# A two-layer kernel: a third matrix buffer, the experts' roots on POOL, a new order of gathers and products, and one outer product in four on DVE

## The chip, the cores and the metric

The kernel runs on one core of one Trainium2 chip. Its engines are PE (matrix products into PSUM), DVE (elementwise work and reductions), ACT (activations and copies), POOL (elementwise work, and the issue of indirect DMAs, called gathers here) and SP (issue of plain DMAs). Each engine works through its own list of instructions in order, and they meet at semaphores. The metric is device time in microseconds (us); less is better.

## The reference

Two layers over x of 16 x 256 rows by 128 columns, all in fp32. Cut to what matters:

```
xn = layernorm(x)
# layer 0
xg = xn * sigmoid(xn @ Wg.T + bg)
y  = recurrence(xg) + xg          # per channel, a linear state of 16: a convolution along 256 steps
a  = layernorm(y) * gamma + beta
for each expert e of 8:           # each row goes to its best 2
    r = xn + gelu(xn @ w1[e] + b1[e]) @ w2[e] + b2[e]
    out[e] = (r - mean(r)) * rsqrt(var(r) + 1e-6) * gamma[e] + beta[e]
x  = x + a + sum of the row's two out[e], weighted by its gates
xn = layernorm(x)
# layer 1: causal linear attention, 16 heads of 8, and a low-rank feed-forward part
Q, K = f(xn @ Wq), f(xn @ Wk);  V = xn @ Wv      # f(t) = t + 1 if t > 0 else exp(t)
S[t] = sum over s <= t of K[s]^T V[s]            # outer products 8 x 8 per head, running sums
att  = (Q[t] . S[t]) / (Q[t] . sum of K[s] + eps) @ Wo + bo
ffn  = gelu((xn @ U1) @ V1 + b1) @ U2 @ V2 + b2
x  = x + att + ffn
```

## The kernel before, in words

Rows are cut into 32 tiles of 128, and eight groups of four tiles (`GT = 4`, `GROUPS = 8`).

**Layer 0, the convolution.** Squarings of the state matrices give the impulse response of each channel, which goes to DRAM (`h_dram`). For each eighth of the channels a DMA (`toeplitz`, L317) reads it back as a 2 MB block of Toeplitz matrices into one of two buffers (`toep`, L105: `big` and `toep2`), and `convolve(g)` (L641) on PE multiplies by it. SP issues blocks 0 and 1 ahead, then after each stored batch of expert tiles the next one, as soon as the convolution that used the buffer is through (L370 to L375); block 7 is issued by ACT (L964). The results are transposed back by `back` (L656) and copied into `y_all` by ACT (`recurred`, L909). Convolutions 0 to 4 lie between the expert tiles, 5 to 7 behind the last.

**Layer 0, the experts.** The rows are sorted by expert into 39 tiles of 256 rows (`MTILES`). Per tile, POOL gathers the rows four tiles ahead (`fetch`) and adds a bias (`shift`); PE transposes and makes two layers of products; ACT does the gelu; DVE adds the residual and takes the statistics (`residual`, L1299). For each four tiles DVE then makes eight inverse roots (`roots`, L1312: `bn_aggr`, then `inverse_root`, L1063, a chain of 12 dependent small instructions) and scales each tile (`scaled`, L1322). SP stores finished tiles, four at a time, the last three as two and one (`BATCHES`, L48). When all are stored, POOL gathers the two expert rows of each token back (`gather`, L481), eight gathers to a group.

**Layer 1.** For each group g, DVE adds the gathered expert rows (`outputs`, L1361; inside `summed` from group 2 on), takes statistics (`collected`, `spread_of`); POOL makes the inverse roots (`roots`, L487); ACT scales; PE transposes and projects; ACT and DVE make the features (`evicted`, `feature`); POOL multiplies out K and V of each tile into 1024 columns (`outer`, L501); PE makes the running sums with a triangular matrix (`running`, L774); DVE multiplies by Q (`read_out`) and folds (`fold`), makes the denominators (`key_sums`, `weigh`, `denominator`, `invert`), normalizes (`attention`, L1413) and adds the output (`delivered`, L1420). POOL's list is: gathers of groups 0 to 2, `roots(1)`, four `outer` of group 0, gathers of group 3, and from then on per group `roots`, four `outer`, eight gathers. DVE's list interleaves group g's second half with group g+1's first (L1511 to L1536).

The orders are written out by hand, per engine; nothing plans them.

## Time and profile before

| | us |
|---|---|
| median of 3 runs (lowest to highest) | 530.73 (529.81 to 532.67) |
| profiled execution | 529.74 |
| its span | 528.0 |

| engine | busy us | share of the span | instructions |
|---|---|---|---|
| PE | 453.5 | 86% | 2698 |
| DVE | 392.7 | 74% | 1106 |
| POOL | 288.5 | 55% | 273 |
| ACT | 271.2 | 51% | 645 |

Busy time is an average over stages with different limits: up to 90 us the squarings and the routing, to 274 us the expert tiles, to 310 us the passage to the second layer, then the eight groups. In the page's slices and in the table by stretches "clock" is the share of full speed that was granted to PE. In a timeline, instructions of one line that follow each other are merged: "x4" counts them, the duration covers them all, and brackets tell how long the engine sat idle before, and for whom. POOL's spans are rough.

### The profile page before, as it was taken

What the parts mean: (1) busy time and instruction counts of PE and PEld (TensorE: products, weight loads), DVE (VectorE), ACT (ScalarE), POOL (GpSimd) and SP (SyncE); (2) the same over time, 40 slices, a digit from 0 to 9 for tenths busy, and PEclk for the clock granted to TensorE, in tenths of its full rate; (3) what the DMA queues carried; (4) which work ended last, traced back from release to release, by engine and by line L of the source; (5) the groups of instructions that cost most, each with busy time, mean ns of one, the idle gap of its engine ahead of it and who ended that gap; (6) DMA issues with size and microseconds to landing.
All of it is one profiled execution on the core that took longest, in us unless ns stands there. A gap on an engine that the chain in (4) does not pass through costs nothing.

```text
span 528.0 us, 9209 instructions
## 1 busy us (share of the span) xinstructions
PE 453.5 (86%) x2698; PEld 323.9 (61%) x2698; DVE 392.7 (74%) x1106; ACT 271.2 (51%) x645; POOL 288.5 (55%) x273
## 2 busy tenths in 40 slices
PE   1899978899999999999997135979997999999974
PEld 1898968787798898999975112325352535345333
DVE  4998798124576787677878485599998899897972
ACT  0334783556776766666743026554663637464300
POOL 6110004745465666657300678888989898856600
PEclk9999998799999999999998656989998989999997
DMA  8994000149186367363216111001110101000001
GB/s 185 229 306 136 2 1 25 41 129 257 34 217 177 112 202 225 76 194 69 53 44 217 49 50 30 20 20 26 35 35 26 40 20 41 20 0 21 0 21 40
DMA packets 57903, 45.26 MB, mean 86 GB/s; under 512 B 9632, under 2 KB 54176, under 8 KB 57856
## 3 DMA queue, kind: packets, MB, share of 16 engines
q1 hardware_dynamic: 51248, 33.27, 21.9%
q0 software_dynamic: 4544, 9.32, 7.8%
q10 hardware_dynamic: 2064, 2.10, 1.2%
q8 instruction: 23, 0.38, 0.3%
q14 instruction: 24, 0.20, 0.1%
HBM read 35.17 MB, written 9.50 MB: 85 GB/s over the span
## 4 chain that ended last, share of the span: by engine, by line
PE 54%; POOL 21%; DVE 11%; issue 8%; DMA 2%; ACT 2%; SPq 1%; ACTq 0%; DVEq 0%; POOLq 0%
PE psum L687 13%; PE psum L698 12%; POOL w_sb L484 11%; PE psum L781 5%; PE psum L550 4%; PE psum L551 3%; POOL xg_all L512 3%; POOL rstd L495 3%; POOL big L512 2%; PE psum L785 2%; PE psum L652 2%; PE psum L674 2%; PE psum L572 2%; DMA x_all<-in_x 1%; POOL toep L512 1%
## 5 line engine op out<-in xcount | busy, mean ns | idle before, releaser
L449 POOL DMA_INDIRECT xt<-rows,source x62 | 59.9, 967 | 96.2 <-DVE source L1251 44.8
L484 POOL DMA_INDIRECT w_sb<-slots_out,pos x64 | 64.4, 1007 | 45.0 <-DMA slots_out<-xt 26.5
L687 PE MATMUL psum<-xT,mid 128*128 128x256 f32 x312 | 75.5, 386 | 1.7 <-ACT mid L934 1.3
L698 PEld LDWEIGHTS psum<-w_sb,mid 128*128 128x128 f32 x624 | 75.7, 192 | 1.9
L698 PE MATMUL psum<-w_sb,mid 128*128 x624 | 75.8, 275 | 0.0
L934 ACT ACTIVATE mid<-psum,b_sb 128x256 f32<-128x256 f32 x156 | 61.4, 478 | 5.6 <-PE psum L687 2.0
L687 PEld LDWEIGHTS psum<-xT,mid 128*128 128x128 f32 x312 | 57.4, 194 | 8.8 <-issue 2.5
L550 PE MATMUL psum<-big 128*128 128x128 f32 (+5 forms) x224 | 46.6, 291 | 12.8 <-POOL big L406 11.8
L1385 DVE TENSOR_TENSOR toep<-psum,xn_all 128x1024 f32<-128x1024 f32 x32 | 38.8, 1218 | 22.1 <-PE psum L785 11.6
L1305 DVE TENSOR_TENSOR xt<-psum,xt 128x256 f32<-128x256 f32 x31 | 13.1, 424 | 46.7 <-PE psum L698 41.6
L551 PE MATMUL psum<-big 128*128 128x128 f32 (+2 forms) x224 | 44.6, 282 | 0.0
L550 PEld LDWEIGHTS psum<-big 128*128 128x128 f32 x224 | 35.7, 201 | 13.1 <-POOL big L402 11.8
L512 POOL TENSOR_TENSOR xg_all<-xn_all,etab 128x1024 f32<-128x1024 f32 x16 | 40.1, 2540 | 0.0
L781 PE MATMUL psum<-xg_all,causal 128*128 128x512 f32 x64 | 34.3, 663 | 6.6 <-POOL xg_all L512 6.6
L1392 DVE TENSOR_REDUCE big<-toep 128x128 f32<-128x1024 f32 x32 | 38.2, 1214 | 0.5
L551 PEld LDWEIGHTS psum<-big 128*128 128x128 f32 x224 | 35.8, 200 | 0.0
L861 ACT COPY big<-psum 128x3 f32<-128x3 f32 (+9 forms) x42 | 7.3, 175 | 47.8 <-PE psum L551 47.8
L752 PE MATMUL psum<-wqkv,xnT 128*128 128x384 f32 x64 | 26.8, 548 | 3.3 <-ACT xnT L1001 2.8
L458 POOL TENSOR_TENSOR xt<-xt,etab 128x256 f32<-128x256 f32 x31 | 23.5, 757 | 10.1 <-PE psum L674 9.5
L781 PEld LDWEIGHTS psum<-xg_all,causal 128*128 128x128 f32 x64 | 12.0, 202 | 27.7 <-issue 15.5
L923 ACT COPY mid<-w_sb 128x512 f32 x39 | 24.3, 624 | 6.6 <-issue 6.1
L1001 ACT COPY xnT<-psum 128x512 f32<-128x512 f32 x8 | 4.7, 585 | 43.9 <-PE psum L744 43.9
(212 smaller groups left out, 1003.0 us busy)
## 6 DMA issues: line engine op xcount, KB each, us to landing
big<-impulse_responses SPq DMA_DIRECT2D x4, 2048.0 KB, 10.3
toep<-impulse_responses SPq DMA_DIRECT2D x3, 2048.0 KB, 12.2
w_sb<-in_w SPq DMA_DIRECT2D x8, 512.0 KB, 8.2
slots_out<-xt SPq DMA_DIRECT2D x7, 512.0 KB, 4.0
x_all<-in_x SPq DMA_DIRECT2D x4, 512.0 KB, 6.2
rows<-xn_all SPq DMA_DIRECT2D x4, 512.0 KB, 5.6
toep<-impulse_responses ACTq DMA_DIRECT2D x1, 2048.0 KB, 8.0
out_x<-mid SPq DMA_DIRECT2D x8, 256.0 KB, 2.3
```

The source lines that it names most:

```text
L449: pool.indirect_dma_start(out=xt(j)[:, q, :], out_offset=None, in_=xn_dram.ap(), in_offset=bass.IndirectOffsetOnAxis(ap=source[:, MQ * j + ...
L484: pool.indirect_dma_start(out=dst[:, t, :], out_offset=None, in_=slots_out.ap(), in_offset=bass.IndirectOffsetOnAxis(ap=pos[:, k, t:t + 1] ...
L512: pool.tensor_tensor(KV[n % 2][q].rearrange("p (h e d) -> p h e d", h=H, e=DH), FE[n % 2][:, 1, cols].rearrange("p (d h a) -> p h a d", h= ...
L550: mm(b[:, SQ_W * i:SQ_W * i + w], Mt[:, g, 0:P], M[:, g, 0:w], start=True, stop=True)
L551: last = mm(bt[:, SQ_W * i:SQ_W * i + wt], M[:, g, 0:P], Mt[:, g, 0:wt], start=True, stop=True)
L687: last = mm(bank[h][:, MW * c:MW * c + MW], w1s[:, j % 2, f:f + P], xT[:, j % 2, :], start=True, stop=True)
L698: last = mm(bank[2 + j % 2][:, P * q:P * q + P], hT[:, j % 2, c, P * q:P * q + P], w2_sb[:, bass.ds(e, 1), c, :].rearrange("p a d -> p (a ...
L752: mm(bank[q % 2][:, 0:3 * P], xnT[:, n % 2, P * q:P * q + P], wqkv[:, :], start=True, stop=True).then_inc(s_a_done, 1)
L781: last = mm(pair[q % 2][:, cols], causal[:, :], KV[g % 2][q][:, cols], start=True, stop=q % 2 == 0)
L934: last = nc.scalar.activation(hT[:, j % 2, 2 * h + c, :], bank[h][:, MW * c:MW * c + MW], ACT.Gelu, bias=b1_sb[:, bass.ds(e, 1), 2 * h + c])
L1385: v.tensor_tensor(wide(prod[q % 2]), wide(pair[q % 2]), FE[g % 2][:, 0, P * q:P * q + P].rearrange("p (h a d) -> p h a d", h=H, a=1).broad ...
L1392: v.tensor_reduce(unscaled[:, q, :], prod[q % 2].rearrange("p (c d) -> p c d", d=DH), AXX, ALU.add).then_inc(s_fold_ready, 1)
```

## The change

Five things are done.

1. `xn_all` serves as a third Toeplitz buffer: buffer g % 3 instead of g % 2. SP issues block 2 behind blocks 0 and 1, when `xn_all` has been read by all its users, and blocks 3 to 7 after convolutions 0 to 4. ACT issues none. `back` waits for no later copy than the sixth.
2. DVE's `roots` of the experts becomes `spreads`, which only aggregates; POOL makes the roots in `expert_roots`, with an add and a power, in the loop that fetches and shifts, behind the shift of the third tile after. The last batch is one of three tiles instead of two and one; its stores stay.
3. POOL issues 20 gathers ahead of the first product instead of 24, makes two products of group 0, then `roots(1)`, a third product, and the remaining gathers of groups 2 and 3. On DVE, group 1's centring and joining come before group 0's `outputs`, and the statistics of groups 1 to 3 between the two features of group 0.
4. The fourth product of each group is made by DVE (`last_outer`), behind `summed`; PE's `running(g, 3)` waits for it.
5. On ACT a small exponential behind the last copy, and in the first round both halves of `hidden_out` ahead of `scaled(1)`.

```diff
-        toep = [t[:, 0:CHD * SEQ].rearrange("p (d u) -> p d u", d=CHD) for t in (big, toep2)]
+        toep = [t[:, 0:CHD * SEQ].rearrange("p (d u) -> p d u", d=CHD) for t in (big, toep2, xn_all[:, :, :].rearrange("p a b -> p (a b)"))]
...
             for g in range(2):
                 toeplitz(sp, g)
+            sp.wait_ge(s_xn_out, 64)
+            sp.wait_ge(s_xg_ready, GROUPS)
+            toeplitz(sp, 2)
...
-                if 2 + b < 7:
+                if 3 + b < GROUPS:
                     sp.wait_ge(s_ssm_done, b + 1)
-                    toeplitz(sp, b + 2)
+                    toeplitz(sp, b + 3)
...
+            def expert_roots(b, n):
+
+                pool.wait_ge(s_spread_ready, b + 1)
+                w = MQ * n
+                chain.mark(pool.tensor_scalar(vem[:, 0:w], mvm[:, 2 * GT * (b % 2):2 * GT * (b % 2) + w, 1], 1e-6, None, ALU.add))
+                chain.wait()
+                pool.tensor_tensor(rsm[:, 2 * GT * (b % 2):2 * GT * (b % 2) + w], vem[:, 0:w], minus_half[:, 0:w], ALU.pow).then_inc(s_root_ready, 1)
...
                 shift(j)
+                if j > 5 and j % 4 == 2:
+                    expert_roots(j // 4 - 1, 4)
+            expert_roots(MTILES // 4, 3)
...
-            for g in range(3):
-                gathers(g)
+            gathers(0)
+            gathers(1)
+            gather(2 * GT)
+            gather(2 * GT + 1)
+            outer(0, 0)
+            outer(0, 1)
             roots(1, 3 * GT)
-            for q in range(GT):
-                outer(0, q)
+            outer(0, 2)
+            gather(2 * GT + 2)
+            gather(2 * GT + 3)
             gathers(3)
...
-                for q in range(GT):
+                for q in range(GT - 1):
                     outer(n, q)
...
                 if g:
-                    pe.wait_ge(s_y_ready, g)
+                    pe.wait_ge(s_y_ready, min(g, 6))
...
-                pe.wait_ge(s_kv_ready, GT * g + q + 1)
+                if q < GT - 1:
+                    pe.wait_ge(s_kv_ready, (GT - 1) * g + q + 1)
+                else:
+                    pe.wait_ge(s_kv_last, g + 1)
...
-            toeplitz(act, 7)
...
+            nc.scalar.activation(warm[:, :], eps_sb[:, :], ACT.Exp)
...
+            def spreads(j, n):
+
+                chain.wait()
+                for i in range(MQ * n):
+                    last = v.bn_aggr(mvm[:, 2 * GT * (j // 4 % 2) + i, :], sts[:, j // 4 % 2, i, :])
+                last.then_inc(s_spread_ready, 1)
...
             def scaled(j):
 
+                dve.wait_ge(s_root_ready, j // 4 + 1)
...
-                        roots(j - 4, 4)
+                        spreads(j - 4, 4)
...
-                    if j == MTILES - 2:
-                        scaled(j - 3)
-                    if j == MTILES - 1:
-                        scaled(j - 3)
-                        roots(j - 2, 2)
-                        scaled(j - 2)
-                        scaled(j - 1)
-            roots(MTILES - 1, 1)
-            scaled(MTILES - 1)
+            spreads(MTILES - 3, 3)
+            for j in range(MTILES - 5, MTILES):
+                scaled(j)
...
+            def last_outer(n):
+
+                if n > 1:
+                    dve.wait_ge(s_cum_done, GT * (n - 2) + GT)
+                elif n:
+                    dve.wait_ge(s_ssm_done, GROUPS)
+                else:
+                    dve.wait_ge(s_xc_ready, GROUPS)
+                cols = slice(P * (GT - 1), P * GT)
+                shape = [P, H, DH, DH]
+                v.tensor_tensor(KV[n % 2][GT - 1].rearrange("p (h e d) -> p h e d", h=H, e=DH),
+                                FE[n % 2][:, 1, cols].rearrange("p (d h a) -> p h a d", h=H, a=1).broadcast_to(shape),
+                                V[n % 2][:, cols].rearrange("p (h e a) -> p h e a", h=H, a=1).broadcast_to(shape), ALU.mult).then_inc(s_kv_last, 1)
...
             joined(0, 0)
+            centred(1, GT)
+            chain.wait()
+            joined(1, GT)
             outputs(0, 0)
...
-            centred(1, GT)
-            chain.wait()
-            joined(1, GT)
             outputs(1, 0)
             dve.wait_ge(s_x_added, 3)
             outputs(1, 1)
-            collected(1, (2, 3))
-            spread_of(1, 3 * GT)
...
             feature(0, 0)
+            collected(1, (2, 3))
             feature(0, 1)
+            spread_of(1, 3 * GT)
...
             summed(2)
+            last_outer(0)
...
                 if m + 1 < GROUPS:
                     summed(m + 1)
+                if front:
+                    last_outer(n)
```

## Rows read from the trace of the kernel before

**Rows 1.** Table by stretches: PE, PEld, DVE, ACT, POOL busy (count), clock, DMA, GB/s.

```profile
130.00:170.00 40.00, 39.55 (x312) 34.63 (x311) 25.51 (x93) 27.97 (x62) 22.60 (x26) 1.00 0.49 136
...
370.00:390.00 20.00, 18.53 (x68) 8.16 (x67) 19.62 (x29) 11.51 (x24) 18.20 (x14) 1.00 0.09 26
```

**Rows 2.** Chain of waits, 255 to 345 us: start, duration, what.

```profile
290.25 1.80 DMA slots_out<-xt
...
292.87 0.98 POOL w_sb L484
...
326.62 2.44 POOL xg_all L512
...
329.10 3.65 PE psum L781 x4
```

**Rows 3.** Timeline, 300 to 360 us: start, duration, engine, line, operation, [idle before].

```profile
304.36 2.31 DVE L1366 SCALAR_TENSOR_TENSOR x_all<-w_sb,gw,x_all 128x128 f32<-128x128 f32 x8 [4.23 <-DMA w_sb<-slots_out,pos]
...
342.25 2.31 DVE L1366 SCALAR_TENSOR_TENSOR x_all<-w_sb,gw,x_all 128x128 f32<-128x128 f32 x8
...
346.28 0.64 DVE L1444 BATCH_NORM_AGGREGATE mv<-stats 128x2 f32<-128x6 f32 x8
```

**Rows 4.** Timeline of DVE, last groups.

```profile
466.60 0.38 DVE L1444 BATCH_NORM_AGGREGATE mv<-stats 128x2 f32<-128x6 f32 x4
...
501.19 0.69 DVE L1417 TENSOR_TENSOR big<-big,z 128x512 f32<-128x512 f32 x1
```

**Rows 5.** Timeline, 262 to 300 us.

```profile
270.23 3.73 PE L698 MATMUL psum<-w_sb,mid 128*128 x32
...
270.36 0.17 DVE L1067 TENSOR_SCALAR ve<-mvm 128x8 f32<-128x8 f32 x1
...
272.57 0.17 DVE L1078 SCALAR_TENSOR_TENSOR rsm<-sq,rsm 128x8 f32<-128x8 f32 x1
...
273.48 0.42 DVE L1305 TENSOR_TENSOR xt<-psum,xt 128x256 f32<-128x256 f32 x1 [0.74 <-DVE rsm L1078]
...
274.34 0.60 DVE L1328 SCALAR_TENSOR_TENSOR xt<-xt,mvm,etab 128x128 f32<-128x128 f32 x2
...
275.62 0.61 DVE L1328 SCALAR_TENSOR_TENSOR xt<-xt,mvm,etab 128x128 f32<-128x128 f32 x2
...
283.96 2.97 PE L652 MATMUL psum<-toep,xc 128*32 128x256 f32 x32 [2.92 <-DMA toep<-impulse_responses]
...
293.05 1.65 DVE L1085 BATCH_NORM_STATS2 stats<-y_all 128x6 f32<-128x128 f32 x8 [2.83 <-ACT y_all L911]
```

**Rows 6.** Timeline of POOL in the second layer.

```profile
371.55 0.71 POOL L490 TENSOR_SCALAR ve<-mv 128x8 f32<-128x8 f32 x1
...
375.49 10.16 POOL L512 TENSOR_TENSOR xg_all<-xn_all,etab 128x1024 f32<-128x1024 f32 x4
...
385.81 1.10 POOL L484 DMA_INDIRECT w_sb<-slots_out,pos  x1 [0.16 <-issue]
...
396.11 1.01 POOL L490 TENSOR_SCALAR ve<-mv 128x8 f32<-128x8 f32 x1
...
470.56 10.19 POOL L512 TENSOR_TENSOR xg_all<-xn_all,etab 128x1024 f32<-128x1024 f32 x4
```

**Rows 7.** Timeline of POOL in the expert stage.

```profile
181.41 0.96 POOL L449 DMA_INDIRECT xt<-rows,source  x1 [2.67 <-PE psum L674]
```

**Rows 8.** Timeline of DVE, one period of the second layer.

```profile
379.17 0.68 DVE L1425 TENSOR_TENSOR mid<-psum,x_all 128x512 f32<-128x512 f32 x1
...
380.35 2.96 DVE L1417 TENSOR_TENSOR big<-big,z 128x512 f32<-128x512 f32 x1
...
397.11 1.03 DVE L1400 TENSOR_TENSOR etab<-xn_all,etab 128x512 f32<-128x512 f32 x1
...
402.84 0.68 DVE L1425 TENSOR_TENSOR mid<-psum,x_all 128x512 f32<-128x512 f32 x1
```

**Rows 9.** The page's part 5, one group of instructions: busy, mean ns | idle before.

```profile
L1385 DVE TENSOR_TENSOR toep<-psum,xn_all 128x1024 f32<-128x1024 f32 x32 | 38.8, 1218 | 22.1 <-PE psum L785 11.6
```

More of the change, by code:

```diff
@@ L128, in two_layer_kernel @@
         mv8 = mv12[:, 0:2 * GT, :]
-        mvm = sb("mvm", [P, 2 * GT, 2])
-        rsm = sb("rsm", [P, 2 * GT])
+        mvm = sb("mvm", [P, 4 * GT, 2])
+        rsm = sb("rsm", [P, 4 * GT])
+        vem = sb("vem", [P, 2 * GT])
         sts = sb("sts", [P, 2, 2 * GT, 6])
@@ L137, in two_layer_kernel @@
         eps_sb = sb("eps_sb", [P, 1])
+        warm = sb("warm", [P, 1])
         xn = xt_sb[:, 0:2 * GT * D].rearrange("p (b q d) -> p b q d", b=2, q=GT)
@@ L235, in two_layer_kernel @@
         s_toep_in1 = sem("toep_in1")
+        s_toep_in2 = sem("toep_in2")
         s_xn_ready = sem("xn_ready")
@@ L262, in two_layer_kernel @@
         s_res_ready = sem("res_ready")
+        s_spread_ready = sem("spread_ready")
+        s_root_ready = sem("root_ready")
         s_st_ready = sem("st_ready")
@@ L277, in two_layer_kernel @@
         s_kv_ready = sem("kv_ready")
+        s_kv_last = sem("kv_last")
         s_cum_done = sem("cum_done")
@@ L306, in two_layer_kernel @@
         s_x_in = [sem(f"x_in{k}") for k in range(4)]
-        s_toep_in = (s_toep_in0, s_toep_in1)
+        s_toep_in = (s_toep_in0, s_toep_in1, s_toep_in2)
         s_xt_in = [sem(f"xt_in{r}") for r in range(4)]
@@ L317, in toeplitz @@
         def toeplitz(eng, g):
-            eng.dma_start(toep[g % 2], bass.AP(tensor=h_dram, offset=g * (CHD * HPAD) + 1,
-                                               ap=[[1, P], [HPAD, CHD], [1, SEQ]])).then_inc(s_toep_in[g % 2], 16)
+            eng.dma_start(toep[g % 3], bass.AP(tensor=h_dram, offset=g * (CHD * HPAD) + 1,
+                                               ap=[[1, P], [HPAD, CHD], [1, SEQ]])).then_inc(s_toep_in[g % 3], 16)
         def sq_banks(lv, q):
@@ L643, in convolve @@
                 b = g % 2
-                pe.wait_ge(s_toep_in[b], 16 * (g // 2) + 16)
+                pe.wait_ge(s_toep_in[g % 3], 16 * (g // 3) + 16)
                 pe.wait_ge(s_xc_ready, g + 1)
@@ L651, in convolve @@
                     k, c = d // 4, d % 4
-                    last = mm(bank[at + k // 2][TILES * c:TILES * c + TILES, SEQ * (k % 2):SEQ * (k % 2) + SEQ], xc[b][:, d, :], toep[b][:, d, :],
+                    last = mm(bank[at + k // 2][TILES * c:TILES * c + TILES, SEQ * (k % 2):SEQ * (k % 2) + SEQ], xc[b][:, d, :], toep[g % 3][:, d, :],
                               start=True, stop=True, tile_position=(0, TILES * c))
@@ L1038, in _ @@
                     hidden_out(n, 0)
+                if g < 0:
+                    hidden_out(n, 1)
                 if m < GROUPS:
@@ L1043, in _ @@
                 if n < GROUPS:
-                    hidden_out(n, 1)
+                    if g >= 0:
+                        hidden_out(n, 1)
                     low_rank_back(n)
@@ L1310, in residual @@
                 chain.mark(last)
-            def roots(j, n):
+            def spreads(j, n):
                 chain.wait()
-                for i in range(MQ * (j % 4), MQ * (j % 4) + MQ * n):
-                    last = v.bn_aggr(mvm[:, i, :], sts[:, j // 4 % 2, i, :])
-                chain.mark(last)
-                chain.wait()
-                cols = slice(MQ * (j % 4), MQ * (j % 4) + MQ * n)
-                inverse_root(rsm[:, cols], mvm[:, cols, 1], 1e-6)
+                for i in range(MQ * n):
+                    last = v.bn_aggr(mvm[:, 2 * GT * (j // 4 % 2) + i, :], sts[:, j // 4 % 2, i, :])
+                last.then_inc(s_spread_ready, 1)
             def scaled(j):
+                dve.wait_ge(s_root_ready, j // 4 + 1)
                 e = experts[j % 8]
@@ L1326, in scaled @@
                 for q in range(MQ):
-                    i, rows = MQ * (j % 4) + q, xt(j)[:, q, :]
+                    i, rows = MQ * (j % 8) + q, xt(j)[:, q, :]
                     last = v.scalar_tensor_tensor(out=rows, in0=rows, scalar=mvm[:, i, 0:1], in1=row(egam), op0=ALU.subtract, op1=ALU.mult)
@@ L1331, in scaled @@
                 for q in range(MQ):
-                    i, rows = MQ * (j % 4) + q, xt(j)[:, q, :]
+                    i, rows = MQ * (j % 8) + q, xt(j)[:, q, :]
                     last = v.scalar_tensor_tensor(out=rows, in0=rows, scalar=rsm[:, i:i + 1], in1=row(ebet), op0=ALU.mult, op1=ALU.add)
@@ L1475, in _ @@
                 v.tensor_scalar(xn[:, 0, q, :], x_all[:, q, :], mv8[:, q, 0:1], rstd8[:, q:q + 1], ALU.subtract, ALU.mult).then_inc(s_n_ready, 1)
-            centred(1, GT)
-            chain.wait()
-            joined(1, GT)
             outputs(1, 0)
```

## The prediction

> **What bounds the kernel now.** I read the table by stretches first [rows 1]. From 130 to 170 us PE is busy 39.55 of 40: while the expert tiles run, PE is the bound. From 370 to 390 us DVE has 19.62, PE 18.53 and POOL 18.20 of 20, three engines close to one another. Then the chain of waits from 255 to 345 us, for what lies between [rows 2]: it is on DVE up to the last store of slots (290.25), then on POOL from the first gather (292.87) over its roots to the first outer product (326.62), and reaches PE at 329.10. No engine is full there; it is a row of waits. Last, the timelines give what each group of the second layer costs. The five periods between the ends of `spread_of` for groups 2 and 7 (346.28 + 0.64 to 466.60 + 0.38, first and last of six) take 120.06 us, 24.0 each [rows 3, 4].
>
> **Expert roots to POOL.** The last expert product ends at 273.96 (270.23 + 3.73), the last tile's store begins at 290.25 [rows 2, 5]. Between lie three root chains of 12 small DVE instructions, 0.2 each: the first from 270.36 to 272.74, 2.4, and two that I take at 2.35 for their fewer columns. All leave DVE. Of the first only 1.35 is won, since tile 37 then waits for its product, half of the 3.73 row, at 272.1, and started at 273.48. Sum 1.35 + 2.35 + 2.35 = 6.1 (rounded up). POOL does the same root with an add and a power, the first two of the four instructions of its `roots`, which take 3.9 together (371.55 to 375.49 [rows 6]); I take 2.6. The statistics of the last three tiles are then ready at 277.3, POOL is done at 279.9, and DVE scales tiles 34 and 35 meanwhile (1.28 each, as from 274.34 to 275.62 [rows 5]: 277.3 + 2.56 = 279.9). So the root is covered just; uncovered it costs up to 2.6. The first gather goes from 292.87 to 286.8. The nine earlier root pairs stand in POOL's queue ahead of the next fetches, about 2.6 us each fourth tile plus the wait for DVE. A tile takes PE about 3.7 (its second products are half of the 3.73 row, its first about as long), fetches run four tiles ahead, and POOL idles 2.67 before one such fetch [rows 5, 7]; I cost them at 0, at most +2 if one fetch comes late.
>
> **Third matrix buffer.** It takes the eighth transfer off ACT's queue and loads it long before. The eighth convolution waited 2.92 for that transfer, began at 283.96 and took 2.97 [rows 5]. With it there, it begins at 281.0 (behind the seventh's transposes), and the last transposes not waiting for a copy, the y copies end some 5 earlier: 287.7, where DVE's first use of y began at 293.05. DVE's first group then needs 7.1 (293.05 to 304.36 - 4.23 idle [rows 3, 5]) and the moved centring of group 1 another 2.4: 297.3. Its gathers land at 304.36 - 6.1 = 298.3. So y is hidden by 1.0; without the buffer it would be last, at 302.5, and cost 4.2. The third transfer now follows the first two on SP, ahead of the first slot store and two convolutions before it is needed: 0, at most +1.
>
> **Gathers and products reordered.** POOL issued 24 gathers before the roots and the first outer product (326.62) [rows 2]; eight take 385.81 to 396.0, 1.25 each with the gaps [rows 6]. Now 20 go ahead: 286.8 + 25 = 311.7. The feature of group 0 is then there: outputs(1) after the 16th landing (308.1) ends at 310.5, the feature at 311.4. Two outer products (2.44 each [rows 2]) end at 316.9 with a short hold; roots to 322.2, third product to 324.6, twelve gathers to 339.8. PE's first running sum starts at about 318, when its hidden rows are through, against 329.10. The table load moved into the wait wins 0 to 1.3, and I take 0, since PE's projections stand beside it.
> DVE: the y statistics (2.5 us) now stand between two features; running sums of group 0 come at 320.5 and 325.2 (the 3.65 of row 329.10 halved, as PE is then busy from 305 on; as slow as in that row, +3.7 [rows 2]). Folds end at 328.7, the four late gathers land at 331.5, and outputs(2) starts there; it started at 342.25. So `spread_of`(2) ends at 336.2 instead of 346.92: **10.7 earlier**. This is the gain of the start, of which 6.1 is the roots' and the rest the order's.
>
> **Fourth product on DVE.** POOL per group: small root work 3.9, four products 10.2, eight gathers 10.3 [rows 6]: 371.55 to 396.11, 24.6 with gaps. One product less makes 22.1. DVE per group: from one addition of the output to the next, 379.17 to 402.84, it ran 23.67 without a pause [rows 8]. Inside, the normalizing multiply `L1417` took 2.96, and 0.69 where POOL was idle [rows 4, 8]: it starts while POOL makes a product and ends 0.6 after that product's end. So of 23.67, 2.27 is a hold, and 21.4 is work. The new product has no row. Near rows: a 128x1024 multiply with one input in PSUM takes 1.22 in the mean [rows 9]; `L1400`, 128x512 and with one operand stepping 16 words like the new one's, takes 1.03, where the plain 128x512 multiply takes 0.69 [rows 4, 8]. Bounds 1.24, and 2.6 (the surplus of `L1400`, 0.34, twice more for 1024 columns with both operands awkward: 1.24 + 4 x 0.34); I take 1.24 + 2 x 0.34 = 1.9, one such operand, as in the nearest row. DVE: 23.3 of work.
> Then the hold. POOL's roots start when `spread_of` ends (T = 0), but DVE's new product (1.9), features and scan (2.5) and `weigh` (1.0) come first; like `L1417` they read two inputs from SBUF, and I take it that they hold POOL as it holds them. So POOL's four small instructions fall between them, and its products start at T = 5.4 and end at 7.9, 10.3 and 12.7. The normalizing multiply is due at T = 11.4 (5.4, two read-outs and two folds of 1.2 each, 1.2 for two short ones) and waits to 12.7: 1.3 to 1.5 each group. Should products start sooner, `weigh` is held by the same amount instead. So DVE is the bound: 24.7 per group, 23.65 in the last two, which have no y statistics (1.05 less). The first period is longer, 26.1, as POOL is still behind by 3.5 and PE's second sum comes late. Sum 26.1 + 2 x 24.7 + 2 x 23.65 = 122.8 against 120.06: **2.7 lost**. `running(n,3)` on PE waits for DVE's product, at T = 1.9; its result is due at T = 7.8 and takes 3.8: hidden.
>
> **End.** The lead at `spread_of`(7) is 10.7 - 2.7 = 8.0. POOL's products of group 6 then start 5.4 after it, where they started 3.6 after (470.56 - 466.98 [rows 4, 6]); with one running sum's slack taken off, 1.0 more is lost. From there PE runs back to back as before. The last group's DVE product ends at 509.0 in the old times, when PE comes to it: 0.2. Total 8.0 - 1.0 - 0.2 = 6.8. The profiled execution took 529.74 (span 528.0): 522.9, rounded 523.0. The median of the runs shown, 530.73, is 1.0 above it, so a median of 523 to 524 would be this forecast.
>
> **Rivals.**
> (a) *No holds, or a cheap product.* For it: which engine asks first can shift by tenths, and a pass through a gap saves 1.4 a group. Periods 26.1 + 2 x 23.3 + 2 x 22.25 = 117.2, a lead of 13.6, time 517.3; with the product at 1.24 besides, 514.0. PE's share, 18.53 of 20 [rows 1], is 22.2 a group, and allows it, nearly. Against: the hold stands in the period read, and POOL's products still fill a third of the time.
> (b) *The roots don't shorten the tail.* If POOL's power takes its time beyond DVE's cover, or the stores pile up (896 KB in 5 us instead of 10), the gathers start as late as before: 10.7 - 6.1 - 3.9 = 0.7, time 529.0. Against: POOL is idle there.
> (c) *Slower: DVE held twice a group.* If the fourth product costs 2.6 and both it and the multiply wait for a POOL product (2.4 + 0.8), a period is 21.4 + 2.6 + 3.2 = 27.2, three of these and two of 26.1 make 133.8, 13.7 lost against 10.7 won, and 1.2 at the end: 534. It decides from 26.1 a group on. For it: DVE has no pause in the period read. Against: POOL's three products last 7.3, and the two instructions stand over 10 apart.
>
> (d) *An even trade in the groups.* DVE's product costs it 1.9, and POOL's missing one (2.44) shortens what DVE's multiply waits for, from 2.27 to under 0.5: periods stay at 24.0, nothing is lost or won there, and the time is 529.74 - 10.7 + 1.2 = 520.2. For it: both sides share one wait. Against: the wait depends on where a product ends, not on how many there are. The Trainium skill's "Perfetto Trace Analysis", § Optimizing Scalar/DVE Operations, says that the two engines share an SBUF read port, so that moving work from one to the other might not help. The trace agrees as far as the held `L1417` goes [rows 8].
>
> **Numbers.** Forecast 0.40, own range 521 to 527. (d) 0.18, (a) 0.23, (b) 0.12, (c) 0.07. Half a per cent, 2.65 us, is about what a measurement of this kernel can tell from no change. Faster by more: all but 0.02 of the forecast, all of (a) and (d), 0.04 of (b): 0.83. Within: 0.10. Slower: (c), 0.07. Range 514.5 to 528.5.
>
> **What would show it.** In the profile after: no small-root instructions on DVE in the expert stage; the last slot store lands at 286 and the first gather at 287; no wait of the eighth convolution for a transfer; POOL's first product at about 311.7; `spread_of`(2) ending near 336; the new DVE product 1.9 long; DVE without pauses from 340 to 460, POOL waiting for statistics each group; periods of 24.7. Wrong would be: a period under 23.5 or over 26, a first gather after 289, PE waiting for fetched tiles before 268, or PE waiting for the fourth product.

## The result and the profile after

The changed kernel takes 528.38 us (median, 525.27 to 530.36), the kernel before beside it 530.65: a ratio of 0.9952 with a 95% interval of 0.9932 to 0.9972. It is faster, but by 2.3 us where the sum forecast 6.8. The profiled execution took 528.49 us, with a span of 526.8, 1.25 less than the one before (529.74).

The passage to the second layer, timeline of the changed kernel (start, duration, engine, line, operation, idle before), where [rows 2, 3, 5] stood before:

```profile
277.53 0.26 POOL L473 TENSOR_SCALAR vem<-mvm 128x6 f32<-128x6 f32 x1 [5.07 <-DVE mvm L1347]
277.88 1.34 POOL L475 TENSOR_TENSOR rsm<-vem,minus_half 128x6 f32<-128x6 f32 x1
...
280.04 4.23 SPq L381 DMA_DIRECT2D slots_out<-xt  x3
...
281.02 1.93 PE L677 MATMUL psum<-toep,xc 128*32 128x256 f32 x32
...
287.49 1.64 DVE L1116 BATCH_NORM_STATS2 stats<-y_all 128x6 f32<-128x128 f32 x8 [3.62 <-ACT y_all L939]
...
287.99 1.11 POOL L504 DMA_INDIRECT w_sb<-slots_out,pos  x1 [8.40 <-issue]
...
313.05 4.87 POOL L532 TENSOR_TENSOR xg_all<-xn_all,etab 128x1024 f32<-128x1024 f32 x2
...
315.10 3.37 DVE L1397 SCALAR_TENSOR_TENSOR xn_all<-xn_all 128x512 f32<-128x512 f32 x1
...
319.38 1.07 POOL L510 TENSOR_SCALAR ve<-mv 128x12 f32<-128x12 f32 x1 [1.47 <-DVE mv L1481]
...
333.82 2.31 DVE L1389 SCALAR_TENSOR_TENSOR x_all<-w_sb,gw,x_all 128x128 f32<-128x128 f32 x8 [2.43 <-DMA w_sb<-slots_out,pos]
...
337.85 0.64 DVE L1481 BATCH_NORM_AGGREGATE mv<-stats 128x2 f32<-128x6 f32 x8
```

The eighth convolution waits for nothing. The last three tiles' root takes POOL 1.6 (0.26 + 1.34) and is covered. The first gather starts 4.9 earlier than in [rows 2]. `spread_of`(2) ends at 338.49, 8.4 earlier. The later ends are 364.99, 390.96, 415.80, 439.60 and 463.09: five periods of 124.60 us in all, against 120.06.

One place in the second layer and the end of it, the same view:

```profile
364.91 1.85 DVE L1436 TENSOR_TENSOR big<-xn_all,etab 128x1024 f32<-128x1024 f32 x1
365.08 1.73 POOL L510 TENSOR_SCALAR ve<-mv 128x8 f32<-128x8 f32 x1 [0.84 <-DVE mv L1481]
...
366.99 2.51 POOL L515 TENSOR_TENSOR rstd<-ve,minus_half 128x8 f32<-128x8 f32 x1 [0.17 <-POOL ve L510]
...
370.66 2.45 POOL L532 TENSOR_TENSOR xg_all<-xn_all,etab 128x1024 f32<-128x1024 f32 x1
...
402.12 2.35 DVE L1454 TENSOR_TENSOR big<-big,z 128x512 f32<-128x512 f32 x1
...
481.50 1.90 DVE L1436 TENSOR_TENSOR xg_all<-xn_all,etab 128x1024 f32<-128x1024 f32 x1
483.32 0.68 DVE L1397 SCALAR_TENSOR_TENSOR xn_all<-xn_all 128x512 f32<-128x512 f32 x1
484.08 5.31 POOL L532 TENSOR_TENSOR toep<-xn_all,etab 128x1024 f32<-128x1024 f32 x2 [8.35 <-DVE xn_all L1397]
...
487.12 3.35 DVE L1419 TENSOR_TENSOR_SCAN etab<-scan_mask,xn_all 128x512 f32<-128x512 f32 x1
489.36 3.35 POOL L532 TENSOR_TENSOR big<-xn_all,etab 128x1024 f32<-128x1024 f32 x1
490.51 3.08 DVE L1423 TENSOR_TENSOR etab<-xn_all,etab 128x512 f32<-128x512 f32 x1
```

DVE's product takes 1.85, and beside it and DVE's next instructions POOL's root work takes 5.6 (365.08 to 370.66), where in [rows 6] it took 3.9. The normalizing multiply is still held (2.35 for 0.69). At the end the product of group 6 stands right ahead of the last group's first feature, for which POOL is idle 8.35; then POOL's products hold DVE's scan and `weigh` (3.35 and 3.08 where they take 1.23 and 1.03 in an earlier group). Such holds are not new: in the kernel before, POOL's products held the last group's second feature and `weigh`, and DVE sat idle ahead of the first feature:

```profile
484.76 0.69 DVE L1374 SCALAR_TENSOR_TENSOR xn_all<-xn_all 128x512 f32<-128x512 f32 x1 [0.92 <-ACT etab L981]
488.29 2.66 DVE L1374 SCALAR_TENSOR_TENSOR xn_all<-xn_all 128x512 f32<-128x512 f32 x1 [2.83 <-ACT etab L981]
...
492.23 3.09 DVE L1400 TENSOR_TENSOR etab<-xn_all,etab 128x512 f32<-128x512 f32 x1
```

The last addition of the output starts at 522.96, 1.2 earlier than the 524.17 of before.

Which row of work sets the pace is read from who waits in the five periods. The waits of POOL's roots for DVE's statistics and of DVE's read-outs for PE's running sums (us in total, times, longest), from the end of `spread_of`(2) to that of `spread_of`(7); first before, then after:

```profile
POOL ve L490 <- DVE mv L1444: 0.2, 1, 0.2
DVE toep L1385 <- PE psum L785: 7.2, 4, 3.4
```

```profile
POOL ve L510 <- DVE mv L1481: 5.5, 4, 2.7
DVE toep L1408 <- PE psum L813: 3.8, 3, 1.8
```

Before, POOL hardly ever waited and DVE did. The chain of work that ended last, followed back over the same periods, says which row that is (start, duration, what; first before, then after):

```profile
347.02 0.60 POOL ve L490
...
449.36 2.46 POOL toep L512
451.86 1.98 PE psum L781 x4
```

```profile
381.45 1.23 DVE toep L1408
...
462.71 0.39 DVE mv L1481 x4
463.18 1.72 POOL ve L510
```

Before, every piece of work on it from 347.02 to 451.82 is POOL's: POOL's row of gathers, roots and products led. After, every piece from 381.45 to 463.10 is DVE's, and POOL waits for it. Busy time would not have told: over the five periods before, DVE is busy 110.6, PE 110.0 and POOL, which led, 101.3 of the 120.06 us.

### The profile page after: what moved, and what is told of

Same layout as the page of the kernel before. It is cut to its first block, busy times and chain, and to the rows that moved or that the text cites. A ratio compares the mean times of both kernels' runs of the same rounds, so it can differ in the third digit from the quotient of the medians.

```text
span 526.8 us, 9090 instructions
## 1 busy us (share of the span) xinstructions
PE 454.1 (86%) x2698; PEld 323.6 (61%) x2698; DVE 380.4 (72%) x982; ACT 271.4 (52%) x646; POOL 295.1 (56%) x285
## 4 chain that ended last, share of the span: by engine, by line
PE 53%; DVE 24%; POOL 9%; issue 8%; DMA 2%; ACT 2%; SPq 1%; ACTq 0%; DVEq 0%; POOLq 0%
PE psum L712 13%; PE psum L723 13%; PE psum L809 4%; POOL w_sb L504 4%; PE psum L575 4%; DVE toep L1408 4%; PE psum L576 3%; DVE big L1415 2%; DVE x_all L1389 2%; PE psum L677 2%; DVE xn_all L1397 2%; PE psum L699 2%; PE psum L813 2%; POOL rstd L515 2%; PE psum L597 2%
## 5 line engine op out<-in xcount | busy, mean ns | idle before, releaser
L809 PE MATMUL psum<-xg_all,causal 128*128 128x512 f32 x64 | 35.4, 680 | 6.4 <-DVE xg_all L1436 3.5
L532 POOL TENSOR_TENSOR xg_all<-xn_all,etab 128x1024 f32<-128x1024 f32 x12 | 29.2, 2460 | 0.0
L1362 DVE SCALAR_TENSOR_TENSOR xt<-xt,rsm,etab 128x128 f32<-128x128 f32 x62 | 22.8, 409 | 4.7 <-DVE xt L1357 1.1
```

What stands on the lines that cost most here:

```text
L532: pool.tensor_tensor(KV[n % 2][q].rearrange("p (h e d) -> p h e d", h=H, e=DH), FE[n % 2][:, 1, cols].rearrange("p (d h a) -> p h a d", h= ...
L809: last = mm(pair[q % 2][:, cols], causal[:, :], KV[g % 2][q][:, cols], start=True, stop=q % 2 == 0)
```

## The experiments

A is the third buffer, B the experts' roots on POOL, C the reordered gathers and products (with the order of DVE's normalizations and the two edits on ACT), D the fourth product on DVE, Z an edit of my own (the reciprocals go to PSUM, see e4). e-runs with the same figure in the third column ran on one chip beside the same runs of the kernel before, whose median it is; the changed kernel ran beside other runs of it, with the same median. The last columns are from one profiled execution each: end of `spread_of`(2), the five periods, and the stretch from `spread_of`(7) to the start of the last addition.

| kernel | us | before | ratio (95%) | (2) ends | 5 periods | stretch |
|---|---|---|---|---|---|---|
| before | | 530.65 | | 346.92 | 120.06 | 57.19 |
| after, ABCD | 528.38 | 530.65 | .9952 (.9932-.9972) | 338.49 | 124.60 | 59.87 |
| e1, ABC | 526.68 | 530.65 | .9943 (.9917-.9969) | 339.46 | 123.36 | 57.53 |
| e2, D | 536.66 | 530.65 | 1.0111 (1.0086-1.0136) | 347.10 | 123.78 | 60.99 |
| e3, AB | 525.11 | 530.65 | .9894 (.9870-.9918) | 343.04 | 118.84 | 57.54 |
| e4, ABCDZ | 526.73 | 530.65 | .9927 (.9898-.9957) | 336.93 | 121.44 | 61.10 |
| e5, ABZ | 524.73 | 530.79 | .9860 (.9829-.9890) | 343.22 | 118.31 | 57.73 |
| e9, ABD | 532.02 | 530.79 | 1.0014 (.9994-1.0035) | 343.31 | 122.94 | 60.99 |
| e10, A | 530.32 | 530.79 | .9986 (.9968-1.0005) | 347.24 | 119.55 | 57.51 |
| e11, B | 526.76 | 530.79 | .9905 (.9876-.9934) | 344.68 | 120.13 | 57.34 |
| e12, ABC, D in 0-6 | 528.41 | 531.82 | .9941 (.9921-.9962) | 338.31 | 125.74 | 61.36 |
| e13, AB, D in 1, 3, 5 | 529.19 | 531.82 | .9964 (.9940-.9987) | 342.02 | 121.67 | 58.31 |
| e14, ABZ, D in 1, 3, 5 | 527.97 | 531.82 | .9924 (.9897-.9950) | 343.57 | 120.46 | 58.85 |
| e15, ABCZ, D in 0, 2, 4 | 523.54 | 531.82 | .9855 (.9823-.9886) | 336.99 | 121.09 | 57.74 |
| e16, ABC, D in 0-5 | 526.95 | 531.14 | .9929 (.9900-.9959) | 339.09 | 126.02 | 58.35 |
| e17, ABCD moved | 526.87 | 531.14 | .9922 (.9894-.9951) | 337.36 | 124.32 | 57.91 |
| e18, ABCZ, D in 0 | 523.79 | 531.14 | .9869 (.9831-.9908) | 337.95 | 121.31 | 57.75 |
| e19, ABCZ, D in 0, 2, 4, moved | 520.38 | 531.14 | .9794 (.9760-.9828) | 338.29 | 118.98 | 57.73 |

Two cautions. Profiles differ ahead of the change already: from 100 to 130 us, where the code of e3 and e5 is the same, the granted clock was 0.98 in the one and 0.94 in the other, and e5 comes to 274 us 1.1 later. So ends of two profiles compare to about 1.5 us; periods and stretches don't carry that shift. And e1's twelve times lie from 525.1 to 531.0 where e3's six lie from 524.2 to 525.7; those of e4 and e16 lie as wide. I don't know why; e1's profile (525.84) and e4's (524.97) are of the lower ones, e12's (530.94) is the slowest of its twelve.

**e1: POOL makes all four products, the rest as changed.**

```diff
-                for q in range(GT - 1):
+                for q in range(GT):
                     outer(n, q)
...
-                if front:
-                    last_outer(n)
```

> The changed kernel with one of its four parts undone: POOL makes all four outer products of a group again; the third buffer, the experts' roots on POOL and the reordered first fetches stay. Theory (the fourth product on DVE turned the groups from a row of POOL work into a row of DVE work, 124.6 us in five periods instead of 120.1, and so ate most of what the start had won): POOL is the bound again, DVE waits for the last outer products before outputs of groups, the last spread_of ends keep a lead of 4 to 6 us on the kernel before only as far as POOL itself started earlier; POOL starts its products later than DVE needs them in the start, so I expect 526 to 529 us and five periods of 119 to 121 us. Rival (the product on DVE is a pure cost of 1.9 us a group, and without it the whole gain of the start comes through): 521 to 524 us, with five periods near 120 and a last spread_of about 8 us earlier than before.

**e2: before, with D alone** (the same lines the other way round).

> The kernel before with one part of the change alone: DVE makes the fourth outer product of each group. Theory (DVE becomes the bound of the groups, with 1.9 us of product and about 1.5 us of a held normalizing multiply a period): the end of the first group's statistics stays near 346.9 us, the five periods take about 124.6 us instead of 120.1, and the kernel takes 532 to 535 us, slower than before. Rival (the product relieves POOL, and with that the periods get shorter): 520 to 528 us, with periods under 119.

**e3: before, with A and B** (C and D taken out of the changed kernel).

> The kernel before with two parts of the change: the third matrix buffer and the experts' roots on POOL; order of the first fetches and all four products on POOL as before. Theory (POOL's chain of gathers and products is what the groups hang on, and it starts 4.9 us earlier): first gather at 288, every spread_of about 4.5 to 5 us earlier than before, periods as before, 525 to 527 us. Rival (the start's lead is given back in the groups whatever is done to the products, because DVE or the fetches set the pace there): 528.5 to 531 us.

e2 and e3 came out as the theory had it, e2 a little worse (536.7 where 532 to 535 were expected). A and B alone win 5.5 us and D alone loses 6.0. e1 fits too, with one miss: its periods are 123.36, not 120. The lead of 3.6 over e3 that the reorder gives DVE at `spread_of`(2) is handed back in the periods, because it never reached POOL, whose first product of group 1 starts at 346.66 in e1 and at 346.93 in e3. The waits in the periods, e1:

```profile
POOL ve L510 <- DVE mv L1479: 1.7, 2, 1.5
...
DVE toep L1406 <- PE psum L811: 10.1, 3, 4.5
```

**e9: changed, without C** (DVE's and ACT's part of C is undone too).

```diff
-            gathers(0)
-            gathers(1)
-            gather(2 * GT)
...
-            outer(0, 2)
-            gather(2 * GT + 2)
-            gather(2 * GT + 3)
+            for g in range(3):
+                gathers(g)
+            roots(1, 3 * GT)
+            for q in range(GT - 1):
+                outer(0, q)
             gathers(3)
```

> The changed kernel with the reordered first fetches undone: third buffer, experts' roots on POOL and the fourth product on DVE, the first group's fetches, centring and statistics in the order of before. Theory (with the product DVE is the bound of the groups, and then, and only then, an earlier start of DVE's row is worth something; the reorder starts it 4.5 us earlier): the first group's statistics end near 343, the five periods take 123.5 to 124.5 us, and the kernel takes 530 to 532 us, some 2 to 3 us more than the changed kernel. Rival (the reorder gives nothing, as it gave nothing without the product, 526.7 against 525.1): 526.5 to 528.5 us.

532.0, as the theory had it, with periods (122.94) a little under the expected. This closes a square: beside A and B, the product costs 6.9 us (6.4 by the ratios) without the reorder and 1.7 with it, where the intervals overlap; the reorder wins 3.6 with the product and nothing (1.6 slower, the intervals overlap) without. The waits in the periods, e9:

```profile
POOL ve L510 <- DVE mv L1472: 8.9, 5, 2.7
...
DVE toep L1399 <- PE psum L808: 1.0, 1, 1.0
```

DVE waits 1.0 us in five periods and POOL 8.9: DVE's row leads, and only then is an earlier start of DVE a gain. The chain that ended last agrees: its pieces in the five periods, added up, are 69 us on POOL and 9 on DVE in e3, and 8 and 90 in e9, which differs from e3 by the product alone.

**e10: before, with A alone. e11: before, with B alone.**

```diff
-        toep = [... for t in (big, toep2)]
+        toep = [... for t in (big, toep2, xn_all[:, :, :].rearrange("p a b -> p (a b)"))]
```

> The kernel before with the third matrix buffer alone. Theory (what the later part hangs on is POOL's row, which starts when DVE's last expert tile is stored; the convolutions are not on it): the eighth convolution no longer waits, but the first gather stays near 293 and the time near 530.5 us (529.5 to 531). Rival (the wait for the matrix is worth its 4.2 us by itself): 526 to 527 us.

> The kernel before with the experts' roots on POOL alone, two matrix buffers. Theory (POOL's first gather at 288 is what counts; the layer's normalization of y comes about 4 us later without the buffer, but DVE waits 4.7 us for the first fetches at that place in the kernel that has both, so it is covered): 525 to 526.5 us, as with both. Rival (as the prediction had it, without the buffer some 4 us are lost): 528.5 to 530 us.

e10 is the theory's: 530.3, the first gather at 292.50. e11 lies 0.3 above the theory's upper end and well under the rival. Its timeline:

```profile
285.16 1.93 PE L669 MATMUL psum<-toep,xc 128*32 128x256 f32 x32 [3.02 <-DMA toep<-impulse_responses]
...
292.63 1.65 DVE L1102 BATCH_NORM_STATS2 stats<-y_all 128x6 f32<-128x128 f32 x8 [7.73 <-ACT y_all L928]
...
300.83 0.35 DVE L1375 SCALAR_TENSOR_TENSOR x_all<-w_sb,gw,x_all 128x128 f32<-128x128 f32 x1 [0.88 <-DMA w_sb<-slots_out,pos]
```

The convolution waits 3.02 for its matrix and y comes late, but DVE still has 0.88 to wait for the gathers. In this order the buffer's worth is covered; what it adds to B (1.6 us by the medians) the intervals don't separate from nothing.

**e4: changed, with Z. e5: A and B, with Z.**

```diff
-                v.reciprocal(z[:, :, :], z[:, :, :]).then_inc(s_z_ready, 1)
+                if g:
+                    dve.wait_ge(s_out_ready, g)
+                v.reciprocal(bank[6][:, 0:GT * H], z[:, :, :].rearrange("p q h -> p (q h)")).then_inc(s_z_ready, 1)
...
-                                z[:, :, :].rearrange("p q (h a) -> p (q h) a", a=1).broadcast_to(shape), ALU.mult).then_inc(s_attn_ready, 1)
+                                bank[6][:, 0:GT * H].rearrange("p (c a) -> p c a", a=1).broadcast_to(shape), ALU.mult).then_inc(s_attn_ready, 1)
```

> The changed kernel with one edit: DVE writes the reciprocals of the denominators into a free bank of PSUM instead of SBUF, so that the normalizing multiply reads one operand from SBUF less (both of its inputs then lie in PSUM) and nothing else of the order changes. Theory (DVE is the bound of the groups, and this multiply is held 1.3 to 1.7 us a period by POOL's two-input products because it reads SBUF too): the multiply falls from 2.1 to 2.4 us to about 0.7, five periods fall by 5 to 8 us, and the kernel takes 520 to 524 us. Rival (POOL's row sets the pace, DVE's hold costs nothing): the multiply falls and DVE waits as much longer for POOL, 528 us. Rival 2 (the multiply is long for another cause than the second input): it stays above 2 us, 528 us.

> The third buffer and the experts' roots on POOL (all four products on POOL, order of before), and the reciprocals in PSUM so that the normalizing multiply is not held. Theory (with all four products on POOL, POOL's row of gathers, roots and products, about 24 us a period, sets the pace, and DVE's 1.0 to 2.3 us less work only becomes idle time): 524 to 525.5 us, against 525.1 without the edit. Rival (the held multiply is on the path of both rows, as DVE's statistics end within 0.2 to 1.5 us of where POOL takes them up): 520.5 to 523 us.

(One bracket of the first text is wrong: only the reciprocals move to PSUM, the multiply's other input stays in SBUF.) The multiply of e4, in all eight groups 0.69:

```profile
399.10 0.69 DVE L1456 TENSOR_TENSOR big<-big,psum 128x512 f32<-128x512 f32 x1
```

So the hold is due to the second input from SBUF. In e4 the periods fall by 3.2 us, less than the 5 to 8 expected, and the time by 1.7, within the intervals' overlap and not to the 520 to 524 expected: with the hold gone, DVE's wait for PE rises from 3.8 to 6.8, and the chain that ended last is no longer DVE's but passes between POOL, DVE and PE (52, 35 and 27 us of it). In e5 nothing is won that the intervals separate from nothing: periods 118.31 against 118.84, and DVE waits twice as long (6.3 in e3). The waits of e5:

```profile
POOL ve L510 <- DVE mv L1471: 2.0, 3, 1.5
...
DVE toep L1396 <- PE psum L805: 11.6, 5, 4.4
DVE toep L1396 <- PE psum L801: 0.9, 1, 0.9
```

With four products on POOL, the hold (0.8 to 2.3 a group in e3), which the prediction booked as part of DVE's bound, costs nothing that can be measured.

**e12, e13, e14, e15, e16, e18: the product on DVE in some groups only.**

```diff
+BY_DVE = (0, 1, 2, 3, 4, 5, 6)        # e12; e13, e14: 1, 3, 5; e15: 0, 2, 4; e16: 0 to 5; e18: 0
...
-                for q in range(GT - 1):
+                for q in range(GT - (n in BY_DVE)):
                     outer(n, q)
...
-                if front:
+                if front and n in BY_DVE:
                     last_outer(n)
```

> The changed kernel with one product given back: the fourth outer product of the last group is made by POOL again, those of groups 0 to 6 by DVE. Theory (behind the last statistics POOL has time and DVE has none: from the last spread_of to the last delivered block the kernel takes 57.2 us before and 59.9 with the change, and the difference is this product and what it holds): that stretch falls to 57 to 58 us, the time to 526 to 527 us. Rival (the stretch is longer for another cause, such as POOL's later products): it stays near 60, the time at 528 to 529 us.

> The third buffer and the experts' roots on POOL, order of before, and the fourth product on DVE in groups 1, 3 and 5 only. Theory (POOL's row of 24 us and DVE's row of 23 us with a hold of about 1.5 are so close that a product of 2.4 us on POOL or 1.9 on DVE tips the bound from the one to the other; half of them still finds DVE at its limit because of the hold): five periods of 119 to 121 us, 525 to 527 us, no gain on 525.1. Rival (the two rows even out over two groups): periods of 114 to 117 us, 520 to 523 us.

> As the one before, and the reciprocals in PSUM, so that the normalizing multiply is not held. Theory (with the hold gone DVE's row is 22 to 23.3 us, POOL's 24 or 21.6, and three products of 2.4 us less on POOL now count): five periods of 115 to 117.5 us, 521 to 523.5 us. Rival (each engine waits for the other in every group, whatever the sum): periods of 119 us and more, 524 to 526 us.

> The changed kernel with the reciprocals in PSUM and the fourth product on DVE in groups 0, 2 and 4 only. Theory (as in the run before, and the reordered first fetches start DVE's row 4 to 6 us earlier, which POOL can follow once it has a product less): first group's statistics at 337, five periods of 117 to 120 us, the stretch behind them 57.5 to 58 us, 519 to 522 us. Rival (POOL sets the pace and gives the earlier start back, as in the kernel with all four products on POOL): 524 to 527 us.

e12 refuted my theory of the end, that group 7's product lengthens it: the stretch grew to 61.36. (Up to the last group's first feature it takes 20.23 us, as in the changed kernel; what is longer lies behind it, 41.13 against 39.64, where this profile has a granted clock of 0.5 from 495.8 to 499.2 us.) e13 misses too: three products already cost 3.7 us on e3 by the ratios, more than the "no gain" expected. e14 comes nearer the rival, and above both ranges: without the hold they still cost 3.4 on e5. e15 ends between the two theories (periods of 121.09, not 117 to 120) and is no faster than e5 without any such product.

> The changed kernel with the fourth products of groups 6 and 7 given back to POOL, those of groups 0 to 5 on DVE. Giving back group 7's alone did not shorten the end. Theory (the product of group 6 is what lies on the path at the end: DVE makes it right ahead of the last group's first feature, while POOL stands idle 8.4 us for that feature): from the last spread_of to the last delivered block 58 to 59 us instead of 59.9 to 61.4, POOL's idle time ahead of the last group's products under 6 us, and 526 to 527.5 us. Rival (the end is set by PE, as the prediction had it, and the products don't matter there): the stretch stays over 59.5, the time at 528 to 529.

> The changed kernel with the reciprocals in PSUM and DVE's product in group 0 only. Theory (POOL, with four products in every later group, sets the pace at 24 us, and the early start counts only as far as POOL has it: its first product of group 1 at 345 instead of 347): 522.5 to 524.5 us, as much as with products of groups 0, 2 and 4. Rival (each product that DVE takes over still helps): 1.5 us or more slower than with three of them, 525 us and more.

e16: without the products of groups 6 and 7 the stretch is 58.35 and POOL waits 4.15 for the last feature. So group 6's product, ahead of the feature, lengthens the end, as the theory said, and the other profiles bear it out: the first feature starts 17.6 to 17.8 us after `spread_of`(7) in the nine with no product of groups 5 and 6 on DVE, 18.9 in the three with group 5's alone (e13, e14, e16), and 20.23 in the changed kernel, e9 and e12, which have both (e4, without the hold, 19.74; e2, at a granted clock of 0.92 in that stretch, 21.36). The time, 526.95, fits, but its interval overlaps that of the changed kernel. e18 is as fast as e15 within the intervals (theory).

**e17: changed, with DVE's product moved. e19: e15 with the same move.**

```diff
                     read_out(n, 0)
+                    last_outer(n)
                     read_out(n, 1)
...
-                if front:
-                    last_outer(n)
```

> The changed kernel with DVE's product of groups 1 to 7 moved from behind the statistics to between the first and the second read-out of its own group, where DVE waits 0.9 to 1.8 us for PE in three of five periods. Theory (part of the product's cost is its place: right behind spread_of it holds POOL's small root work, 5.6 us from there to the first product instead of 3.9, and the last group's first feature): roots and first product 3.9 us apart again, five periods of 121 to 123 us instead of 124.6, 524.5 to 527 us. Rival (DVE is full, and there the product and POOL's products hold one another instead): periods of 124 us and more, 528 us or more.

> The changed kernel with the reciprocals in PSUM, DVE's product in groups 0, 2 and 4 only, those of 2 and 4 between the first and second read-out of their group. Theory (both rows have some slack, and in that place the product doesn't hold POOL's roots): 1 to 2.5 us faster than with the same products behind the statistics, 519.5 to 522.5 us. Rival (place is worth nothing): 523 to 524.5 us.

e17, timeline of one group:

```profile
389.58 0.58 POOL L510 TENSOR_SCALAR ve<-mv 128x8 f32<-128x8 f32 x1 [2.09 <-DVE mv L1481]
...
393.37 2.44 POOL L532 TENSOR_TENSOR toep<-xn_all,etab 128x1024 f32<-128x1024 f32 x1
...
403.04 1.89 DVE L1436 TENSOR_TENSOR big<-xn_all,etab 128x1024 f32<-128x1024 f32 x1
```

Roots to first product take 3.8 again and the stretch falls by 2.0, as the theory had it; the periods don't fall (124.32), as the rival had it: DVE now waits 0.3 us in all five, it is simply full. The time's interval overlaps that of the changed kernel. With fewer products and no hold (e19) the move does pay: 520.4 us, 2.1% under before (1.7 to 2.4%) and under the changed kernel as well. Against e15 the intervals just touch; against e18, beside the same runs, they are apart: moved, the products of groups 2 and 4 win 3.4 us over leaving them on POOL. e19, timeline:

```profile
375.59 0.69 DVE L1457 TENSOR_TENSOR big<-big,psum 128x512 f32<-128x512 f32 x1
...
378.12 1.89 DVE L1437 TENSOR_TENSOR xg_all<-xn_all,etab 128x1024 f32<-128x1024 f32 x1
...
378.77 2.02 POOL L505 DMA_INDIRECT w_sb<-slots_out,pos  x1 [0.30 <-issue]
```

There the product meets POOL's gathers, of which it holds one by 1.1 us (2.02 against 0.94), and not its products or roots. In e19 the chain that ended last has 51 us on PE, 42 on POOL and 18 on DVE in the five periods: the next bound is PE.

## Why the prediction was wrong

The sum was -10.7 (start) + 2.7 (periods) + 1.2 (end) = -6.8. The two profiles give -8.4 + 4.5 + 2.7 = -1.2. Each of the three terms missed in the same direction, by 2.3, 1.8 and 1.5.

- **Expert roots to POOL.** Right in mechanism and nearly in size: DVE's last tile was scaled 6.3 us earlier (6.1 said), the root took 1.6 and not 2.6, no fetch came late. But the first gather moved by 4.9: three stores now fall into 4.2 us, and the last takes 3.3 to land instead of 1.80 [rows 2]. That is rival (b)'s pile-up, at a fifth of its price. Alone the roots win 4.0 us (e11). The changed kernel's last store, DMA view from 278 to 289 us (line, KB, median us to landing):

```profile
slots_out<-xt SPq DMA_DIRECT2D x1, 128.0 KB, 3.3
```

- **Third buffer.** No wait, y there at 287.5 (287.7 said). By itself it wins nothing (e10). The 4.2 that its absence was to cost in the new order was not tried; in the old order it is covered (e11).
- **Gathers and products reordered.** DVE's statistics come 8.4 earlier and not 10.7: 1.2 from the stores, the rest because POOL's first two products, now moved ahead, hold the second feature, which stands between them and the statistics (3.37 for 0.69), and POOL then waits for these. That hold was not in the sum.
- **Fourth product on DVE.** Its 1.9 (measured 1.83 to 1.92), the hold (1.0 to 1.7 in the periods, 1.3 to 1.5 said), POOL's late products (5.4 to 5.7 after the statistics from the second period on, 5.4 said) and DVE as the row that leads are as said. `running(n,3)` is not hidden as said: PE waits for DVE's product in six groups, 5.7 us in all, a sign that the prediction itself named as wrong; in group 0 DVE's read-out then waits 0.92 for PE. The periods are 26.50, 25.97, 24.84, 23.80 and 23.49: the first is 0.4 and the second 1.3 longer than said, the others fit. In both, DVE waits for a running sum that PE made late, in part at a granted clock of 0.50, the lower of its two levels (1.2 GHz). The sum of the periods has no such stretch. Two of them in the changed kernel (columns as in [rows 1]), then its timeline:

```profile
339.60:346.40 6.80, 6.10 (x7) 2.52 (x8) 6.45 (x7) 0.35 (x2) 5.78 (x8) 0.50 0.11 29
373.80:377.20 3.40, 3.40 (x12) 0.72 (x10) 3.33 (x4) 0.00 (x0) 3.40 (x2) 0.50 0.16 50
```

```profile
340.30 3.78 PE L809 MATMUL psum<-xg_all,causal 128*128 128x512 f32 x4 [2.57 <-DVE xg_all L1436]
...
347.08 1.23 DVE L1408 TENSOR_TENSOR toep<-psum,xn_all 128x1024 f32<-128x1024 f32 x1 [0.92 <-PE psum L813]
...
373.17 3.24 PE L809 MATMUL psum<-xg_all,causal 128*128 128x512 f32 x4 [1.60 <-POOL xg_all L532]
...
381.45 1.23 DVE L1408 TENSOR_TENSOR toep<-psum,xn_all 128x1024 f32<-128x1024 f32 x1 [1.05 <-PE psum L813]
```

  These four matrix products take 3.78 and 3.24 us there and 1.88 to 1.99 at full clock. e2, e9, e12 and e16 have such a stretch in their second period too and take 25.95 to 25.96 for it; e4 has none there, and its second period is as long as its third (24.33). No run sets the clock, so that it is the cause of the 1.1 between the second period and the third is read from the profiles and not tested.
- **End.** Here the step itself failed: "with one running sum's slack taken off, 1.0 more is lost". 2.45 was lost, and not on the way over PE. POOL's products of group 6 start 5.3 after `spread_of`(7) (5.4 said), but what is late is DVE: the last group's first feature, on which POOL and then everything waits, starts 17.78 after `spread_of`(7) before, with 0.92 of idle time ahead of it, and 20.23 in the changed kernel, with none. DVE's products of groups 5 and 6 (1.83 and 1.90) stand in its list in between, the latter right ahead of the feature (e16). From that feature to the last addition it is 39.41 before and 39.64 after: there the 0.2 said holds.

So the step that cost most is the product's price. In the square it is 6.9 (e9 against e3) where the sum had 2.7 + 1.2 = 3.9, and the reorder beside it wins 3.6 where the sum had 10.7 - 6.1 = 4.6. Order and product together were forecast at -4.6 + 3.9 = -0.7 us and measured at +3.3 (528.4 against e3's 525.1).

Apart from the three terms there is an error of reading, and it hid that A and B alone would have been the better change. I took the period of 23.67 in [rows 8], "without a pause", for DVE's own and the hold in it for lost time. In that stretch DVE waits for nothing, but in the next it waits 3.4 for PE, and 7.2 in the five periods together. And I followed the chain of waits up to 345 us only; over the groups it lies on POOL, at about 24 a group, with the hold in DVE's slack (e5). On POOL the start won only what roots and buffer gave (first product of group 1 at 346.9 in e3, 346.7 in e1, 350.8 before). The reorder's gain counts only if DVE leads, and DVE leads only once the product is there, which costs more than the reorder gives.

Of the rivals, (d) falls with e9 and e2: the product is no even trade. (a) falls with e4: without the hold the time is 526.7, not 517. (c), one more hold of DVE a group, did not come; where the product alone was put on DVE (e2) the kernel did get slower, by 6.0, with one hold and a group of 24.8. The Trainium skill's "Perfetto Trace Analysis", § Optimizing Scalar/DVE Operations, cited with (d), warns that moving work between these two engines might not help; by e2 and e9 it did not here.

## What to carry to other kernels

Before moving work between two engines that are both nearly full, read from the waits and from the chain of work, over that stage itself, who waits for whom: an engine "without a pause" may be filling its pauses with holds that cost nothing. A lead counts only on the engine whose row leads; give each term of a sum the engine on which it is won. A product that must move goes where it meets neither the other engine's roots nor its products, and in as few groups as the two rows need to even out (e19; whether three is the best number was not tried).

## What was not expected of the hardware

- A DVE multiply with two inputs in SBUF took up to 2.96 us beside POOL's products [rows 8]; with one of the two in PSUM it took 0.69 in every group (e4, e5). The Trainium skill's "SBUF — State Buffer", § Who interferes with whom, says that a DVE instruction with at most one input in SBUF, outside the two-port modes, doesn't contend with POOL; the trace agrees.
- DVE's product, with two inputs in SBUF, also held a gather's issue on POOL: 2.02 us beside it in e19 and 2.28 in the changed kernel, where most gathers take 0.94.
- The hold is not always one product long: the second feature stood 3.37 us, over both of POOL's back-to-back products, which ended at 317.92.
